# Windowed attention's head: weights loaded and split by quarters, preparations reordered

### What is the reference?

```python
q = (x @ Wq.T + bq).reshape(B, S, N_HEADS, D_K)
k = (x @ Wk.T + bk).reshape(B, S, N_KV_HEADS, D_K)
v = (x @ Wv.T + bv).reshape(B, S, N_KV_HEADS, D_K)
q = _rope(_rmsnorm(q, qn_w), cos, sin)
k = _rope(_rmsnorm(k, kn_w), cos, sin)
...
scores = jnp.einsum('bhqd,bhkd->bhqk', q, k) * scale
mask = (idx[:, None] < idx[None, :]) | (jnp.abs(idx[:, None] - idx[None, :]) > WINDOW // 2)
attn = jax.nn.softmax(jnp.where(mask, MASK_FILL, scores), axis=-1)
out = jnp.einsum('bhqk,bhkd->bhqd', attn, v).transpose(0, 2, 1, 3).reshape(B, S, D)
return out @ Wo.T + bo
```

### What does the change do?

The weights arrive in four transfers, one for each slice k, each with a semaphore. ScalarE converts each slice as its semaphore comes; VectorE makes the low parts of slices 0, 2 and 3, GpSimd that of slice 1 (before: half each). TensorE's first projection waits slice by slice. GpSimd clears the spare rows of kT behind its slice and not ahead of it; TensorE waits for that ahead of the first q step and no longer waits at the stage's start. ScalarE's bias rows come in the other order and release VectorE one by one; its conversions of identity and mask to bf16 move into the second round, and the waits for the tables and the mask move to their first uses. Nothing is changed in the arithmetic or outside this stage.

```diff
--- before.py
+++ after.py
@@ -1220,9 +1220,10 @@
         def cnt(name, per=1):
             return Count(c.sem("s4_" + name), per)
-        weights, small = c.sem("s4_weights_loaded"), c.sem("s4_small_loaded")
+        weights, small = [c.sem(f"s4_weights{k}_loaded") for k in range(KD)], c.sem("s4_small_loaded")
         bias_in, wo_in = c.sem("s4_bias_loaded"), c.sem("s4_wo_loaded")
-        w_hi, w_lo_pool, w_lo_dve = c.sem("s4_w_hi_ready"), c.sem("s4_w_lo_first_half"), c.sem("s4_w_lo_second_half")
+        w_hi, w_lo_pool, w_lo_dve = c.sem("s4_w_hi_ready"), c.sem("s4_w_lo_by_pool"), c.sem("s4_w_lo_by_dve")
+        kT_cleared = c.sem("s4_kT_rows_cleared")
         zeros_set, q_frame = c.sem("s4_zeros_set"), c.sem("s4_q_bank_rows_cleared")
         tables = c.sem("s4_tables_ready")
         bias_hi, bias_lo = c.sem("s4_bias_hi_ready"), c.sem("s4_bias_lo_ready")
@@ -1301,7 +1302,8 @@
         @block.sync
         def _(sp):
-            sp.dma_start(w[:, :, :], d["l1a_wqkvT"].rearrange("(k p) n -> p k n", p=P)).then_inc(weights, 16)
+            for k in range(KD):
+                sp.dma_start(w[:, k, :], d["l1a_wqkvT"].rearrange("(k p) n -> p k n", p=P)[:, k, :]).then_inc(weights[k], 16)
             for r in (0, SB):
                 sp.dma_start(braw[r:r + 1, 0:NQKV], d["l1a_bqkv"]).then_inc(bias_in, 16)
                 sp.dma_start(braw[r:r + 1, NQKV:], d["l1a_bo"]).then_inc(bias_in, 16)
@@ -1321,12 +1323,13 @@
             pool.memset(bias[:, :].bitcast(F32), 0.0)
             pool.drain()
             pool.memset(ones[0:1, :].bitcast(F32), 1.0)
-            pool.memset(ones[SB:SB + 1, :].bitcast(F32), 1.0)
+            pool.memset(ones[SB:SB + 1, :].bitcast(F32), 1.0).then_inc(zeros_set, 1)
             pool.drain()
-            pool.memset(kT[STK:P, :, :].bitcast(F32), 0.0).then_inc(zeros_set, 1)
+            pool.wait_ge(w_hi, 2)
+            pool.tensor_tensor(w_l[:, 1, :], w[:, 1, :], w_h[:, 1, :].bitcast(F32), ALU.subtract).then_inc(w_lo_pool, 1)
             pool.drain()
-            pool.wait_ge(w_hi, 1)
-            pool.tensor_tensor(w_l[:, 0:2, :], w[:, 0:2, :], w_h[:, 0:2, :].bitcast(F32), ALU.subtract).then_inc(w_lo_pool, 1)
+            pool.memset(kT[STK:P, :, :].bitcast(F32), 0.0).then_inc(kT_cleared, 1)
+            pool.drain()
             for ph, b, *s in seq:
                 if ph == "C":
@@ -1362,16 +1365,13 @@
             for k in range(KD):
                 turned_hi(0, k)
-            act.wait_ge(weights, 16)
-            act.activation(w_h[:, :, :], w[:, :, :], ACT.Copy).then_inc(w_hi, 1)
+            for k in range(KD):
+                act.wait_ge(weights[k], 16)
+                act.activation(w_h[:, k, :], w[:, k, :], ACT.Copy).then_inc(w_hi, 1)
             act.wait_ge(bias_in, 16 * 4)
             act.wait_ge(zeros_set, 1)
-            act.activation(bias[0:1, :], braw[0:1, :], ACT.Copy)
-            act.activation(bias[SB:SB + 1, :], braw[SB:SB + 1, :], ACT.Copy).then_inc(bias_hi, 1)
-            act.wait_ge(small, 16 * 5)
-            act.activation(idb[:, :], c.ident[:, :], ACT.Copy)
-            act.activation(mask[:, :], maskf, ACT.Copy).then_inc(bf_ready, 1)
-            act.wait_ge(tables, 1)
+            for row in (SB, 0):
+                act.activation(bias[row:row + 1, :], braw[row:row + 1, :], ACT.Copy).then_inc(bias_hi, 1)
             act.wait_ge(q_frame, 1)
             for ph, b, *s in seq:
@@ -1379,6 +1379,10 @@
                     turned_hi(b, s[0])
                 elif ph == "Pq":
                     t = s[0]
+                    if b == 0 and t == 1:
+                        act.wait_ge(small, 16 * 5)
+                        act.activation(idb[:, :], c.ident[:, :], ACT.Copy)
+                        act.activation(mask[:, :], maskf, ACT.Copy).then_inc(bf_ready, 1)
                     act.wait_ge(*ps.full(0, ("Pq", b, t)))
                     if t >= 2:
                         act.wait_ge(*ms_ready.after(b, t - 1))
@@ -1427,6 +1431,8 @@
                 elif ph == "e":
                     h = s[0]
                     act.wait_ge(*ps.full(0, ("e", b, h)))
+                    if b == 0 and h == 0:
+                        act.wait_ge(tables, 1)
                     if h % 4 == 0 and b * NH + h >= NPB:
                         act.wait_ge(*ps.full(0, ("o", *divmod((b * NH + h - NPB) // 4, NKV), 1)))
                     act.activation(probsT[:, h % NPB, :, :].rearrange("p a n -> p (a n)")[:, 0:NBL * P],
@@ -1448,8 +1454,9 @@
             dve.memset(ps.ap(("q", 0, 0))[STK:P, :], 0.0).then_inc(q_frame, 1)
             for k in range(KD):
                 turned_lo(0, k)
-            dve.wait_ge(w_hi, 1)
-            dve.tensor_tensor(w_l[:, 2:KD, :], w[:, 2:KD, :], w_h[:, 2:KD, :].bitcast(F32), ALU.subtract).then_inc(w_lo_dve, 1)
+            for k in (0, 2, 3):
+                dve.wait_ge(w_hi, k + 1)
+                dve.tensor_tensor(w_l[:, k, :], w[:, k, :], w_h[:, k, :].bitcast(F32), ALU.subtract).then_inc(w_lo_dve, 1)
             dve.wait_ge(bias_hi, 1)
             dve.tensor_tensor(bias[SB:SB + 1, :], braw[SB:SB + 1, :], bias[SB:SB + 1, :].bitcast(F32), ALU.subtract) \
                .then_inc(bias_lo, 1)
@@ -1476,7 +1483,6 @@
             dve.drain()
             dve.tensor_scalar(bound[:, :], bound[:, :], float(HD), None, ALU.mult).then_inc(tables, 1)
             dve.wait_ge(tables, 1)
-            dve.wait_ge(bf_ready, 1)
             roots = 0
             for ph, b, *s in seq:
@@ -1540,8 +1546,6 @@
         @block.tensor
         def _(pe):
-            pe.wait_ge(zeros_set, 1)
-
             def turned(key, rows, source):
                 ps.wait_empty(pe, 0, key)
                 for t in range(T):
@@ -1552,9 +1556,12 @@
                 out = ps.ap(key)[:, 0:hi - lo]
                 ps.wait_empty(pe, 0, key)
                 for k in range(KD):
+                    if b == 0 and t == 0 and lo == 0:
+                        pe.wait_ge(*((w_lo_pool, 1) if k == 1 else (w_lo_dve, {0: 1, 2: 2, 3: 3}[k])))
                     split3(pe, out, (c.xhi[:, k, t * P:(t + 1) * P], c.xlo[:, k, t * P:(t + 1) * P]),
                            (w_h[:, k, lo:hi], w_l[:, k, lo:hi]), k == 0, False)
                 if b == 0 and t == 0:
+                    pe.wait_ge(bias_hi, 2)
                     pe.wait_ge(bias_lo, 1)
                 pe.matmul(out, ones[:, :], bias[:, lo:hi], start=False, stop=True).then_inc(ps.filled(key), 1)
@@ -1567,9 +1574,6 @@
                     if t == 0:
                         for k in range(KD):
                             pe.wait_ge(*ps.released(0, ("X", b, k)))
-                    if b == 0 and t == 0:
-                        pe.wait_ge(w_lo_pool, 1)
-                        pe.wait_ge(w_lo_dve, 1)
                     projected(key, b, t, 0, D)
                 elif ph == "Pk":
                     projected(key, b, s[0], D, NQKV)
@@ -1580,6 +1584,7 @@
                 elif ph == "q":
                     if s[0] == 0 and b == 0:
                         pe.wait_ge(bf_ready, 1)
+                        pe.wait_ge(kT_cleared, 1)
                     if s[0] == 0:
                         pe.wait_ge(*stacked.after(b, T))
                     if s[0] == NH // 2:
```

### What did one profiled run look like?

How to read it: one execution, slowest core, us unless ns; L and a number is a source line. 1 busy time by engine, 2 the same in 40 slices (tenths; PEclk the granted TensorE clock), 3 DMA queues, 4 the chain that set the end, 5 groups by cost and what they waited for, 6 DMA issues and landing times. The chain is left out here.

```text
span 2569.4 us, 36165 instructions
## 1 busy us (share of the span) xinstructions
PE 2187.9 (85%) x12664; PEld 1555.7 (61%) x12664; DVE 1408.9 (55%) x2138; ACT 1207.9 (47%) x2272; POOL 909.8 (35%) x569
## 2 busy tenths in 40 slices
PE   5989989867895787795999999999999999967772
PEld 4555646446774665554777767777777677744340
DVE  4656666644545435542555665557556755552637
ACT  3636464534324635534555545554555555531513
POOL 3525242410003202203455455555555555530101
PEclk9999999988897999997999999999999999988886
DMA  2000000010001000003111211121111111111001
GB/s 109 1 1 1 1 1 1 1 62 1 1 1 48 1 1 1 1 1 117 36 38 49 74 49 49 49 73 33 41 49 49 49 49 49 49 37 69 1 1 65
DMA packets 62367, 84.15 MB, mean 33 GB/s; under 512 B 6132, under 2 KB 41332, under 8 KB 61752
## 3 DMA queue, kind: packets, MB, share of 16 engines
q1 hardware_dynamic: 62264, 82.76, 9.5%
HBM read 74.36 MB, written 4.19 MB: 31 GB/s over the span
## 5 line engine op out<-in xcount | busy, mean ns | idle before, releaser
L1925 DVE RECIPROCAL s_inv_sums<-banks 128x512 f32<-128x512 f32 x64 | 214.8, 3356 | 343.3 <-PE banks L2038 340.0
L1799 POOL TENSOR_TENSOR s_qk_rstd<-s_mean_sq,minus_half 128x8 f32<-128x8 f32 x64 | 118.7, 1854 | 502.0 <-DVE s_mean_sq L1912 502.0
L2031 PE MATMUL banks<-s_probsT,s_v 128*128 128x512 f32 x512 | 231.2, 594 | 0.0
L1862 ACT ACTIVATE s_probsT<-banks,s_minus_bound,s_qk_rstd 128x512 f32<-128x512 f32 x256 | 177.0, 782 | 92.5 <-PE banks L200 88.5
L594 DVE TENSOR_REDUCE s_neg_max<-banks 128x1 f32<-128x512 f32 x256 | 165.4, 684 | 87.9 <-PE banks L660 86.3
L543 ACT ACTIVATE s_probsT<-banks 128x512 f32<-128x512 f32 x256 | 148.7, 600 | 81.5 <-PE banks L674 79.1
L1833 ACT ACTIVATE s_squares<-banks 128x512 f32<-128x512 f32 x64 | 38.2, 597 | 288.0 <-PE banks L200 287.9
L198 PE MATMUL banks<-s_w_proj_hi,xT_hi 128*128 (+1 forms) x512 | 170.8, 334 | 2.9 <-DVE s_ctxT_lo L1973 2.9
L2031 PEld LDWEIGHTS banks<-s_probsT,s_v 128*128 128x128 f32 x512 | 97.6, 191 | 111.1 <-issue 108.5
L1792 POOL TENSOR_TENSOR s_w_proj_lo<-s_w_proj_raw,s_w_proj_hi 128x2048 f32 (+1 forms) x33 | 152.0, 4607 | 14.0 <-ACT s_w_proj_hi L1825 14.0
L1808 POOL TENSOR_TENSOR s_probs_pair_sums<-s_probsT 128x1024 f32<-128x1024 f32 x64 | 151.0, 2360 | 7.2 <-issue 7.2
(11 more groups left out here) (409 smaller groups left out, 5896.4 us busy)
## 6 DMA issues: line engine op xcount, KB each, us to landing
s_w_proj_raw<-l1x_wq SPq DMA_DIRECT2D x33, 512.0 KB, 4.6
s_w_out_raw<-l1x_wo SPq DMA_DIRECT2D x33, 512.0 KB, 3.6
s_w_proj_raw<-l1x_wk SPq DMA_DIRECT2D x33, 256.0 KB, 4.8
s_w_proj_raw<-l1x_wv SPq DMA_DIRECT2D x33, 256.0 KB, 5.1
x_all<-x SPq DMA_DIRECT2D x4, 1024.0 KB, 12.3
s_ctxT<-ctxT SPq DMA_DIRECT2D x8, 512.0 KB, 5.7
x_cur<-x_all SPq DMA_DIRECT2D x4, 1024.0 KB, 7.7
out<-x_all SPq DMA_DIRECT2D x4, 1024.0 KB, 4.3
```

The source lines that it names most:

```text
L1799: pool.tensor_tensor(rs[:, j, :, :], ms[:, j, :, :], c.mhalf[:, 0:T * HP].rearrange("p (t h) -> p t h", h=HP), ALU.pow) \
L1862: act.activation(probsT[:, h, k, :], pb.ap(("e", h, k)), ACT.Exp, bias=bound[:, 0:1], scale=rs[:, 1, k, h:h + 1]).then_inc(pb.freed(("e", ...
L1925: dve.reciprocal(inv[:, h, :], pb.ap(("sum", h))).then_inc(pb.freed(("sum", h)), 1)
L2031: mm = pe.matmul(pb.ap(("o", h)), v[:, k, h * DX:(h + 1) * DX], probsT[:, h, k, :], start=(k == 0), stop=(k == T - 1))
```

### How long did it take before?

| | us |
|---|---|
| median of 3 runs (2570.89 to 2572.88) | 2571.3 |
| the profiled execution: its time / its span | 2571.21 / 2569.4 |
| PE (TensorE) busy | 2187.9 (85%) |
| DVE (VectorE) / ACT (ScalarE) / POOL (GpSimd) busy | 1408.9 / 1207.9 / 909.8 |
| 781.0 to 793.5: PE busy, granted clock | 3.53 of 12.5, 0.64 |
| 793.5 to 800.0: PE busy, granted clock | 6.29 of 6.5, 0.63 |
| 800 to 830: PE busy, granted clock | 18.86 of 30, 0.81 |
| ACT copies of the two bias rows end | 790.7 |
| DVE low part of the bias, start and length | 790.74, 3.95 |
| DVE tables, first and last start | 794.72, 797.06 |
| first bias matmul (L1559) starts | 798.69 |
| first mean of squares (DVE L1488) starts | 801.08 |
| ACT idle before its second round's first copy (803.64) | 0.82 |
| first key transposes (PE, from s_k_stacks) start | 826.47 |

### What did the forecast say?

The prediction saw the window stage's head as a chain of serial waits, no engine at its limit. Bias product 8.3 us earlier, less 0.5 to 1 us, left about 7.5 us: 2563.8 us, range 2560.8 to 2568.0.

### Did it help?

The edit hardly moved the run time (-0.25%).

| | before | after |
|---|---|---|
| median, us (13 runs each, taken together) | 2571.19 | 2565.22 |
| lowest to highest, us | 2569.13 to 2574.75 | 2563.53 to 2567.06 |
| span of the profiled execution, us | 2569.4 | 2564.4 |
| window stage, first weight issue to the next stage's first weight issue | 390.28 | 382.55 |
| its head, first weight issue to the first key transposes | 48.83 | 40.39 |

The ratio is 0.9975 with a 95% interval of 0.9967 to 0.9984: 6.0 us by the medians, 4.1 to 8.5 us by the interval. The change is faster, by 0.16 to 0.33% by the interval, so whether the gain passes 0.2% is not settled. One execution of the last kernel of the experiments took 4461.81 us, against 2566.41 to 2569.52 in its nine others; no run shows why, and its ratio goes without it.

The account below looks back on a forecast made before the run.

Parts of the forecast that it names:

- the mechanism: Window stage's head: three links ending in series; early transposes and conversion by quarters bring the bias product 8.3 us earlier.
- the 0.5 to 1 us for tables and mask: Behind the head's bias product: later mask landing, VectorE's tables and moved conversions take 0.5 to 1 us off the gain.
- Transposes near 777.9, 3.6 us earlier: Stage start: without the wait for GpSimd's clearing of kT, TensorE's transposes start near 777.9, 3.6 us earlier.
- The first bias matmul 8.3 us earlier: End of the first projection: bias product near 790.4 where it came at 798.69, 8.3 us earlier.
- GpSimd's quarter: Weight subtraction: GpSimd's single quarter costs at most 2.5 us and should end near 786 to 786.5.
- The bias low part no longer shares its time with a 5 us GpSimd subtraction: VectorE's bias subtraction moves earlier with the bias product, clear of GpSimd's 5 us subtraction; no separate size given.
- the 0.9 us of conversions in ScalarE's second round: Identity and mask conversions, 0.9 us, moved into ScalarE's second round, whose slack was 0.8 us.
- the nine matmuls behind GpSimd's slice: First projection: nine of twelve matmuls remain after GpSimd's quarter, at 0.43 us each on the low clock.
- the way it named to a slower kernel: Small loads land later, tables end after first squares, TensorE stays longer at low clock; eats the 8 us, ending at 2573 us.
- Behind the head the stage is a shift in time: Rest of the window stage only shifts, ended by a barrier, so about 7.5 us should reach the end, 0.3%.

Follow-up runs that it names:

- the last kernel of the experiments: Kernel before, with GpSimd subtracting slice 1 alone, VectorE slices 0, 2 and 3, and ScalarE converting slice by slice; 2567.86 us, ratio 0.9988.

### Why the prediction came out as it did

The main cause of the measured outcome is that a chain of steps, each of which waited for the whole of the one ahead, was cut into slices that run over one another, and began 3.8 us earlier. The first bias matmul, which ends the chain, came 11.73 us after the stage's first weight issue and not 21.05. The head below is the stretch from that issue to the first key transposes. With only the conversion and subtraction of the weights cut into slices (and GpSimd's share of the subtraction halved), the stage's head shortened by 3.1 us out of the 8.4 us of the whole change, and the kernel's ratio to before was 0.9988 (0.9978 to 0.9998), about half of the whole gain. Undone singly in the changed kernel, three other parts were worth less of the head each: the early transposes 2.1 us, TensorE's waits by slices 1.6, the four transfers 1.2. Of these only the first shows in the whole time (2566.9 us with the transposes made to wait again, against 2565.2); with one transfer it was 2564.0 and with one wait for all slices 2563.8 us. By the stage's length, from one trace each, the early transposes (3.1 us) weigh as much as the split (3.4), so which of these two is larger is not settled. These worths hold only in their company: the early transposes alone in the kernel before shortened the head by 0.96 us and left the time where it was (1.0002, 0.9992 to 1.0012). No run took back the new order of the preparations alone. From rows of the changed kernel, an estimate: in the old order VectorE's bias subtraction would start when both of ScalarE's bias copies end, 790.16 and not 789.02, and the tables behind it would end at 794.2 and not 793.0. ScalarE waited for the tables ahead of its first squares then, so these would start at 794.2 and not 792.10, and the second ones, which the first mean of squares needs, about 1 us late. So the new order may be worth about 1 us of the head here, which is not shown.

Point by point:

- The forecast was 2563.8 us, 7.5 below before, with 2560.8 to 2568.0 as its range. Measured were 2565.2 us, 6.0 below by the medians, with a ratio of 0.9975 (0.9967 to 0.9984). The time lies in the range and the mechanism was the forecast one; the sizes of several terms were off, in both directions. That the stage shortened by 7.7 us, so close to the 7.5 forecast, is in part luck: 1.0 us more was won ahead of the bias matmul and the 0.5 to 1 us for tables and mask was not lost, but 0.9 and 0.7 us went to the clock, for which the sum had no term.
- "Transposes near 777.9, 3.6 us earlier": they started 0.04 us after the stage's first issue instead of 3.83.
- "The first bias matmul 8.3 us earlier": it came 11.73 us after the first issue, not 21.05, so 9.3 us earlier. The term that was mis-sized is GpSimd's quarter, put at up to 2.5 us from half of its 4.99 us row; it took 1.86 us. The 4.99 us were not work alone: VectorE's subtraction beside it (788.31 to 790.07) held it up, and VectorE's bias subtraction, which took 3.95 us, ended 1.34 us behind it; the same instruction took 1.48 us in the changed kernel. When GpSimd got one slice and VectorE three, released together, VectorE's three took 4.30 us instead of 2.64 and GpSimd's 2.57 instead of 1.86. The Trainium skill, SBUF — State Buffer, section "SBUF: two separate sides", says that the port pair VectorE and GpSimd share is "an **exclusive lock**, not a bandwidth split", held for a whole instruction when VectorE's operation has two SBUF inputs and GpSimd's reads SBUF. By that page the two subtractions take their sum and not their maximum, and the trace agrees nearly: 4.30 us for all four slices, against 2.64 + 1.86 = 4.50.
- "The bias low part no longer shares its time with a 5 us GpSimd subtraction" held: 1.48 us instead of 3.95.
- "I take 0.5 to 1 us off for the tables and the mask": this step failed. It had the mask land 1.2 us later, near 790, and VectorE's tables end behind that, just as the first squares were ready. But the mask landed 10.3 us after the stage's first issue where it had been 11.2, although it was issued 1.3 us later; the tables started right behind the bias low part (790.54), and VectorE then idled 1.56 us ahead of its first mean of squares. From the first to the second mean of squares it was 4.46 us (794.60 to 799.06) after and 4.43 before (801.08 to 805.51), so the 0.9 us of conversions in ScalarE's second round cost nothing. All 8.4 us that the first mean of squares had won were there at the first key transposes.
- What the sum left out is the clock. It counted the nine matmuls behind GpSimd's slice at the low clock, rightly (787.36 to 791.37, 4.0 us), but not the key projection behind them, more than half of which now ran at 1.2 GHz too: from the first bias matmul to the second took 1.66 us before and 2.53 after (791.37 to 793.90). That is 0.9 of the 9.3 us. Of the way it named to a slower kernel, tables too late and more time at the low clock, only this second half came, and it cost 0.9 us here and, by the next point, about 0.7 behind the head.
- "Behind the head the stage is a shift in time": nearly. The stage shortened by 7.73 us, 0.7 less than its head. The granted clock over the ten microseconds from the first key transposes was 0.70 before and 0.63 after. A longer share at 1.2 GHz by 0.14 of ten microseconds is 1.4 us at half speed, so, as an estimate, 0.7 us of delay, the size of the loss. In the six other kernels the loss follows the same clock: with kT cleared first in the changed kernel it was 0.56 and the stage gave back 1.7 us; with the late clearing alone in the kernel before 0.67 and 0.4 us; with only the low parts shared out differently 0.68 and 0.2 us; and where it was 0.69 to 0.72 the stage's gain equalled the head's within 0.3 us. Why the clock there differs from kernel to kernel stays open.
- From 7.7 us in the stage to 6.0 in the medians: the interval, 4.1 to 8.5 us, holds both, and the work behind the stage is the same. It took 1401.48 us in the profiled execution before and 1402.21 in that after, and 1399.01 to 1401.64 in the six other kernels, whose code there is the same too. That the difference is scatter of this kind is likely, and was not shown for the medians.

The clock behind the head is read from this row of the changed kernel (columns: stretch, its length, busy time and instructions of PE, PEld, DVE, ACT and POOL, granted clock, DMA share, GB/s):

```profile
820.03:830.03 10.00, 9.09 (x37) 7.41 (x38) 1.72 (x3) 5.97 (x11) 0.75 (x1) 0.63 0.01 2
```

and for the kernel before:

```profile
826.47:836.47 10.00, 9.31 (x42) 7.51 (x43) 1.72 (x3) 6.65 (x12) 0.75 (x1) 0.70 0.01 2
```

### What carries over to other kernels?

When a stage opens with load, convert, subtract and multiply, each waiting for the whole of the last, write down what each step waits for and what the next wait will be once that one goes. A single wait removed may only uncover the next (0.96 us out of 3.8 here). When a chain is cut into slices, look at its middle first: here the cut in conversion and subtraction, with GpSimd's share halved, alone won 3.1 us of the head, while the cuts at its two ends, the transfer and TensorE's waits, were worth 1.2 and 1.6 us of the head and nothing that the whole time resolves. Price a row that stands beside another engine's row by an uncontended row of the same instruction: two subtractions on VectorE and GpSimd that run together can cost their sum. And compare executions stage by stage from the stage's own first instruction: here a 2.0 us difference ahead of the stage would have hidden a quarter of the gain.

### What did the runs show of the hardware?

- VectorE and GpSimd subtractions on SBUF held each other up for whole instructions (4.30 and 2.57 us released together, 2.64 and 1.86 expected from rows in which the other waited). Five kernels released two slices to VectorE while GpSimd's subtraction ran; they took 2.35 to 2.87 us, each time the rest of GpSimd's row and 1.76 us for the two, less 0.1. GpSimd's clearing of kT's spare rows (787.45 to 789.25) beside VectorE's subtraction of two slices in the changed kernel did not hold it up: those took 2.35 us, 0.08 less than the 1.76 us of work and the 0.67 us from 786.64 to the end of GpSimd's subtraction.
- TensorE's return to 2.4 GHz at the head of the stage did not come at a fixed distance from the start of its work. It came 13.4 to 13.7 us after the stage's first weight issue in four kernels whose projection began 6.1 to 9.8 us after it, and 17.1 to 20.5 us after it in four whose projection began at 13.3 to 16.1. Among the first four, part of a delay ahead of the projection was given back (2.2 us late at GpSimd's slice, 1.2 at the end of the head with one transfer). The Trainium skill, TensorE: Matmul & The Clock Gate, section "Part 1: The HAM clock gate (the "warmup" mystery)", says that the same kernel shows different numbers of slow matmuls from run to run; each kernel here has one trace, so no run here shows it for one kernel. From kernel to kernel the clock after the head ran from 0.56 to 0.72 over ten microseconds of nearly the same work.
- Four transfers of 384 KB landed 4.7 us after their issue (median), where one of 1536 KB took 6.4. Behind the three further issues the mask landed no later (10.3 us after the stage's first issue, 11.2 before), while the 1024 KB load issued last landed 0.6 us later (14.4 for 13.9).
- One instruction of four slices converted 128 x 3072 elements in 2.75 us; four of 128 x 768 took 3.03, so cutting it cost 0.3 us in all.
